# Negated row maxima to all partitions by a row in DRAM and a broadcast transfer

### Which function is being tuned?

```python
def _L0_attn_ref(query, Wq, bq, Wk, bk, Wv, bv, Wo, bo, conv_w, conv_b):
    b, s, e = query.shape
    h, dh = (H, DH)                       # 16 heads of 8
    Q = (query @ Wq.T + bq).reshape(b, s, h, dh).transpose(0, 2, 1, 3)
    ...
    scores = jnp.einsum('bhqd,bhkd->bhqk', Q, K) / np.sqrt(dh)
    x = scores.transpose(0, 2, 1, 3).reshape(b * s, h, s)
    x = lax.conv_general_dilated(x, conv_w, window_strides=(1,), padding=[(KS // 2, KS // 2)], dimension_numbers=('NCW', 'OIW', 'NCW'))
    x = x + conv_b[None, :, None]
    scores = x.reshape(b, s, h, s).transpose(0, 2, 1, 3)
    weights = jax.nn.softmax(scores, axis=-1)
    out = jnp.einsum('bhqk,bhkd->bqhd', weights, V).reshape(b, s, e)
    return out @ Wo.T + bo
```

### Which lines change?

For heads 1 to 15, `negmax` is written by a transfer to a row in DRAM (`shift_rows`), and a second transfer reads the row back into all 128 partitions of `shift`. So that four columns give 512 contiguous numbers of the row, the products for the maxima take as weights every fourth query of a block of 512. The products with the identity matrix, ScalarE's copies and their places in the ring of banks remain for head 0 only. `negmax` is worked out six tiles after the first products of its last candidate tile, which are tiles 10, 26, 42 and 58 of a head (22, 34, 46 and 60 in head 0), in place of tiles 21, 33, 49 and 57.

```diff
-NEGMAX_AT = [kt * NC + 1 for kt in (5, 8, 12, 14)]
+NEGMAX_AFTER = MAX_AFTER + 3
+NEGMAX_AT = {(h, s + NEGMAX_AFTER): (G % NT) // TPC for (h, s), G in MAX_AT.items() if G % TPC == TPC - 1}
...
-SHIFT_AT = tuple(s + 1 for s in NEGMAX_AT)
-RING = [item for s in range(TILES)
-        for item in [("tile", s)] + [("shift", c) for c in range(NC) if SHIFT_AT[c] == s]]
...
+    negmax_out, shift_in = sem("negmax_out"), [[sem(f"shift_in{par}{c}") for c in range(NC)] for par in range(2)]
...
-    def score_bank(par, kind, n):
-
-        return (par * len(RING) + RING.index((kind, n))) % SRING
-
-    def bank_before(par, kind, n, last):
-
-        q = RING.index((kind, n))
-        before = [(0, par, k) for k in reversed(RING[:q]) if not (last and k[0] == "shift")]
-        before += [(1, 1 - par, k) for k in reversed(RING)]
-        return next((back, *k) for back, p, k in before if score_bank(p, *k) == score_bank(par, kind, n))
+    q_tiles = q_hi[:, :].rearrange("k (c p j) -> k c j p", c=NC, j=TPC)
+    def score_bank(h, s):
+
+        return score_pv_ps[:, (h * TILES + s) % SRING, :]
...
+            def shift_row(g, c):
+
+                row = shift_rows[g, c * BANK:(c + 1) * BANK]
+                sp.wait_ge(negmax_ready, g * NC + c + 1)
+                sp.dma_start(row.rearrange("(p j) -> p j", j=TPC), negmax[:, c * TPC:(c + 1) * TPC]).then_inc(negmax_out, 16)
+                sp.wait_ge(negmax_out, 16 * ((g - 1) * NC + c + 1))
+                if g >= 2 and c == 0:
+                    sp.wait_ge(sub_done, (g - 1) * TILES)
+                sp.dma_start(shift[:, g % 2, c, :], row.partition_broadcast(P)).then_inc(shift_in[g % 2][c], 16)
+
+            def raw_load(q):
...
+            for g in range(1, H - 1):
+                for c in range(NC):
+                    shift_row(g, c)
+            sp.wait_ge(pool_step, pool_count(H - 1, "klo"))
+            raw_load(0)
+            raw_load(1)
+            for c in range(NC):
+                shift_row(H - 1, c)
+            for q in range(2, PREP_LOADS):
+                raw_load(q)
...
-                    mm = nc.tensor.matmul(banks[:, 2 * which + k, :], q_hi[:, t * P:(t + 1) * P],
+                    mm = nc.tensor.matmul(banks[:, 2 * which + k, :], q_tiles[:, t // TPC, t % TPC, :],
...
-            def wait_for_bank(h, par, kind, n, last):
-
-                back, k, m = bank_before(par, kind, n, last)
-                if h == 0 and back:
-                    pe.wait_ge(shift_ready, NC)
-                elif k == "shift":
-                    pe.wait_ge(shift_ready, (h - back + 1) * NC + m + 1)
-                else:
-                    pe.wait_ge(sub_done, (h - back) * TILES + m + 1)
-
-            def shift_tile(g, c, dst):
-
-                pe.wait_ge(negmax_ready, g * NC + c + 1)
+            def shift_tile(c, dst):
+
+                pe.wait_ge(negmax_ready, c + 1)
                 for j in range(TPC):
                     mm = nc.tensor.matmul(dst[:, j * P:(j + 1) * P], negmax[:, c * TPC + j, None].broadcast_to([P, P]), identb[:, :],
                                           start=True, stop=True)
                 mm.then_inc(shift_done, 1)
 
-            def score_tile(h, par, s, last):
+            def score_tile(h, par, s):
                 kt, c = divmod(s, NC)
                 ks, qs = slice(kt * P, (kt + 1) * P), slice(c * BANK, (c + 1) * BANK)
-                dst = score_pv_ps[:, score_bank(par, "tile", s), :]
-                wait_for_bank(h, par, "tile", s, last)
+                dst = score_bank(h, s)
+                if h or s >= SRING:
+                    pe.wait_ge(sub_done, h * TILES + s - SRING + 1)
+                elif s == 0:
+                    pe.wait_ge(shift_ready, NC)
...
-                    if s in SHIFT_AT and not last:
-                        c = SHIFT_AT.index(s)
-                        wait_for_bank(h, par, "shift", c, last)
-                        shift_tile(h + 1, c, score_pv_ps[:, score_bank(par, "shift", c), :])
...
-            def copy_shift(g, c, src):
-                act.wait_ge(shift_done, g * NC + c + 1)
-                if g >= 2 and c == 0:
-                    act.wait_ge(sub_done, (g - 1) * TILES)
-                nc.scalar.activation(shift[:, g % 2, c, :], src, ACT.Copy).then_inc(shift_ready, 1)
+            def copy_shift(c, src):
+                act.wait_ge(shift_done, c + 1)
+                nc.scalar.activation(shift[:, 0, c, :].rearrange("k (p j) -> k j p", j=TPC),
+                                     src.rearrange("k (j p) -> k j p", j=TPC), ACT.Copy).then_inc(shift_ready, 1)
 
             def negative_maximum(g, c):
 
                 act.wait_ge(max_ready, g * NT + (c + 1) * TPC)
                 if g:
                     act.wait_ge(pool_step, pool_count(g, "bias"))
-                    act.wait_ge(shift_done, (g - 1) * NC + c + 1)
+                if g == 1:
+                    act.wait_ge(shift_done, c + 1)
+                elif g:
+                    act.wait_ge(negmax_out, 16 * ((g - 2) * NC + c + 1))
...
-                    if s in NEGMAX_AT and not last:
-                        negative_maximum(h + 1, NEGMAX_AT.index(s))
-                    if s in SHIFT_AT and not last:
-                        c = SHIFT_AT.index(s)
-                        copy_shift(h + 1, c, score_pv_ps[:, score_bank(par, "shift", c), :])
+                    if (h, s) in NEGMAX_AT:
+                        negative_maximum(h + 1, NEGMAX_AT[h, s])
...
-                if kt == 0:
-                    dve.wait_ge(shift_ready, h * NC + c + 1)
+                if kt == 0 and h:
+                    dve.wait_ge(shift_in[par][c], 16 * ((h + par) // 2))
+                elif kt == 0:
+                    dve.wait_ge(shift_ready, c + 1)
```

More of the change, by code:

```diff
@@ L148, in build @@
             with ExitStack() as ctx:
-                attention(nc, *alloc(ctx), keep, attn, W_gate, W_up, W_down)
+                shift_rows = nc.dram_tensor("shift_rows", (H, S), BF16, kind="Internal").ap()
+                attention(nc, *alloc(ctx), keep, attn, W_gate, W_up, W_down, shift_rows)
         with ExitStack() as ctx:
@@ L323, in _, with attention @@
                 last.then_inc(v_done, 1)
-def attention(nc, sb, ps, sem, keep, attn, W_gate, W_up, W_down):
+def attention(nc, sb, ps, sem, keep, attn, W_gate, W_up, W_down, shift_rows):
     ident, identb, U = (keep[n] for n in ("ident", "identb", "U"))
@@ L379, in _ @@
         def _(sp):
-            sp.wait_ge(pool_step, pool_count(H - 1, "klo"))
-            for q in range(PREP_LOADS):
+            def shift_row(g, c):
[7 more added lines that the diff above has]
+            def raw_load(q):
                 i, es = q // 2, slice(q % 2 * NX // 2, (q % 2 + 1) * NX // 2)
@@ L514, in head @@
                 for s in range(TILES):
-                    score_tile(h, par, s, last)
+                    score_tile(h, par, s)
                     if (h, s) in MAX_AT:
@@ L537, in _ @@
             for c in range(NC):
-                shift_tile(0, c, score_pv_ps[:, c, :])
+                shift_tile(c, score_pv_ps[:, c, :])
             for h in range(H):
@@ L597, in _ @@
             for c in range(NC):
-                copy_shift(0, c, score_pv_ps[:, c, :])
+                copy_shift(c, score_pv_ps[:, c, :])
             for h in range(H):
@@ L620, in subtract @@
                 dve.wait_ge(score_done, h * TILES + s + 1)
-                nc.vector.tensor_tensor(probs[:, (h * NT + kt) % PRING, c, :], score_pv_ps[:, score_bank(par, "tile", s), :],
+                nc.vector.tensor_tensor(probs[:, (h * NT + kt) % PRING, c, :], score_bank(h, s),
                                         shift[:, par, c, :], ALU.add).then_inc(sub_done, 1)
```

### Where does the old version spend its time?

How to read it: one execution, slowest core, us unless ns; L and a number is a source line. 1 busy time by engine, 2 the same in 40 slices (tenths; PEclk the granted TensorE clock), 3 DMA queues, 4 the chain that set the end, 5 groups by cost and what they waited for, 6 DMA issues and landing times. The chain is left out here.

```text
span 1614.5 us, 24507 instructions
## 1 busy us (share of the span) xinstructions
PE 1501.1 (93%) x9037; PEld 663.7 (41%) x9037; DVE 1227.6 (76%) x2213; ACT 1078.3 (67%) x1258; POOL 553.3 (34%) x333
## 2 busy tenths in 40 slices
PE   6898999999999999999999999999999758899997
PEld 4333333333333333333333333333335435456665
DVE  5677888888788878788888878887878768855554
ACT  2676767776777677777767777777767444466564
POOL 0751523425060606152442516060100014455554
PEclk9899999999999999999999999999999869999999
DMA  2000000000000000000000000000103000000000
GB/s 37 1 1 1 1 1 1 0 1 1 1 1 1 1 1 1 1 1 1 1 1 1 1 1 1 1 1 0 53 1 105 1 1 1 1 8 1 7 7 7
DMA packets 11320, 10.18 MB, mean 6 GB/s; under 512 B 3272, under 2 KB 8144, under 8 KB 11216
## 3 DMA queue, kind: packets, MB, share of 16 engines
q1 hardware_dynamic: 11216, 8.82, 2.1%
HBM read 7.77 MB, written 1.05 MB: 5 GB/s over the span
## 5 line engine op out<-in xcount | busy, mean ns | idle before, releaser
L621 DVE TENSOR_TENSOR probs<-score_pv_ps,shift 128x512 f32<-128x512 f32 x1024 | 671.9, 687 | 234.1 <-PE score_pv_ps L485 233.3
L585 ACT ACTIVATE probs<-probs,cb 128x1024 f32<-128x1024 f32 x512 | 588.3, 1149 | 202.2 <-DVE probs L621 194.5
L483 PE MATMUL score_pv_ps<-q_hi,kc_hi 128*128 128x512 f16 x1024 | 389.8, 381 | 14.0 <-DVE probs L621 12.3
L484 PE MATMUL score_pv_ps<-q_lo,kc_hi 128*128 128x512 f16 x1024 | 388.1, 379 | 0.0
L485 PE MATMUL score_pv_ps<-q_hi,kc_lo 128*128 128x512 f16 x1024 | 388.1, 379 | 0.0
L550 ACT ACTIVATE dif_abs<-max_ps 128x1024 f32<-128x1024 f32 x248 | 251.6, 1015 | 127.5 <-PE max_ps L434 125.9
L610 DVE CUSTOM_DVE_ANT_0 dif_abs<-max_ps,dif_abs 128x1024 f32<-128x1024 f32 x248 | 301.2, 1214 | 0.8 <-ACT dif_abs L550 0.7
L495 PE MATMUL score_pv_ps<-probs,vpad 128*32 128x512 f32 x2048 | 246.8, 599 | 2.0 <-ACT probs L585 2.0
L419 POOL COPY cb<-cb_all 128x2 f32<-128x2 f32 x15 | 2.8, 186 | 673.5 <-ACT probs L585 673.5
L483 PEld LDWEIGHTS score_pv_ps<-q_hi,kc_hi 128*128 128x128 f16 x1024 | 99.7, 97 | 237.9 <-DVE probs L621 103.8
L741 POOL TENSOR_TENSOR a_lo<-a,a_hi 128x512 f16<-128x512 f32 x128 | 148.1, 1163 | 136.0 <-ACT a_hi L804 129.1
(11 more groups left out here) (194 smaller groups left out, 1523.2 us busy)
## 6 DMA issues: line engine op xcount, KB each, us to landing
kc_scratch<-L_ffn_W_down SPq DMA_DIRECT2D x2, 1024.0 KB, 5.3
x<-L_attn_query SPq DMA_DIRECT2D x4, 256.0 KB, 4.9
out<-x SPq DMA_DIRECT2D x16, 64.0 KB, 1.7
taps_all<-L_attn_conv_w SPq DMA_DIRECT2D x8, 3.0 KB, 2.4
w_raw<-L_attn_Wq SPq DMA_DIRECT2D x1, 64.0 KB
w_raw<-L_attn_Wk SPq DMA_DIRECT2D x1, 64.0 KB
w_raw<-L_attn_Wv SPq DMA_DIRECT2D x1, 64.0 KB
w_raw<-L_attn_Wo SPq DMA_DIRECT2D x1, 64.0 KB
```

The source lines that it names most:

```text
L483: nc.tensor.matmul(dst, kc_hi[:, par, ks], q_hi[:, qs], start=True, stop=False)
L484: nc.tensor.matmul(dst, kc_hi[:, par, ks], q_lo[:, qs], start=False, stop=False)
L585: nc.scalar.activation(two, two, ACT.Exp, bias=cb[:, par, 0:1], scale=1.0 / SQD).then_inc(exp_done, 1)
L621: nc.vector.tensor_tensor(probs[:, (h * NT + kt) % PRING, c, :], score_pv_ps[:, score_bank(par, "tile", s), :], shift[:, par, c, :], ALU.a ...
```

### What were the times without the change?

| | |
|---|---|
| median of 3 runs | 1613.82 us (1613.28 to 1615.76) |
| profiled execution: own time, span | 1616.3 us, 1614.5 us |
| granted TensorE clock, mean | 0.98 of full speed |
| busy share of the span | PE 93%, DVE 76%, ACT 67%, POOL 34% |
| 500 to 600 us | PE 95.89 us, DVE 81.22 us, ACT 73.00 us busy, clock 1.00 |
| score subtraction, L621 DVE | x1024, 671.9 us busy, mean 687 ns |
| exponential, L585 ACT | x512, 588.3 us busy, mean 1149 ns |
| score products, L483 to L485 PE | x1024 each, 380 ns each with overlap |

### What happened to the run time?

Run time went down by 3.2%.

The changed kernel took 1562.26 us (median of 4 runs, 1560.1 to 1567.52) beside 1613.55 us before (median of 4): a ratio of 0.9684, interval 0.9662 to 0.9706, or 51 us. The profiled execution of the changed kernel has a span of 1560.1 us and a mean granted clock of 0.98, as before.

A forecast was written before the change was run, and what follows sets the result against it. The prediction took attention to be bound by TensorE's stream of products (busy 95.9%). Gains of 13.2 us for the stream and 3 us for the ring slots, with nothing for the copies, made 16 us: 1598 us, between 1583 and 1611.

The forecast's parts named there:

- The stream of the products with the identity matrix: In attention, removing 60 groups of four products with the negated maxima, 0.22 us each, saves 13.2 us on the path.
- The wait ahead of these products: TensorE's 18.6 us wait before the groups mostly stays, since the next score tile takes the bank and awaits the same subtraction.
- The place that each group takes in the ring of three banks: Each removed group frees a slot, so the second tile behind may start one subtraction earlier: 3 us gained in all.
- ScalarE's copies count as nothing: The removed copies' 35 us leave ScalarE, which does not set the pace in attention, so no gain is counted.
- The transfers come in time, with little to spare: A head's last row, leaving at tile 58, takes 8.7 us of the 10.5 us before tile 67's subtraction needs it.
- The slower outcome that the prediction named: Two transfers take about 14 us, delaying head-opening subtractions 3.5 us in 15 heads: 52 us lost, 1650 us; slower, chance 0.13.
- Weights at a stride of four elements: The candidate products' strided weight loads hide in the 0.2 us of the product before, at no expected cost.

### Why was the prediction wrong?

The forecast was 1598 us, between 1583 and 1611, as a gain of 16 us; the change made 1613.55 us into 1562.26, a gain of 51. The direction was right and the size was not. The main cause of the gain is waiting that went with the products and copies, not their work: with all of them kept, no transfer added, and only the places of the negated maxima and of the products in the program and the numbering of the banks moved, the kernel before fell from 1612.3 (timed beside it) to 1574.5 us, 38 of the 51 us. From the start of the first score tile to the start of the last subtraction, the traces divide the gain so:

| step | attention, us | gain |
|---|---|---|
| kernel before | 1199.5 | |
| ring of banks counted on from head to head | 1184.7 | 14.8 |
| and no wait at the four groups of products of a head | 1160.5 | 24.1 |
| changed kernel: groups and copies gone, transfers in | 1149.2 | 11.3 |

Point by point:

- **The stream of the products with the identity matrix, 60 groups of 0.22 us or 13.2 us: right.** With such products alone put back into the changed kernel, the intervals behind tiles 22, 34, 50 and 58 grew from 1.08 to 1.30 us, 0.89 us a head, 13.4 us in 15 heads. The last line of the table is 2 us less, because head 1, for which a transfer came late (below), took 2.3 us longer than the others.
- **The wait ahead of these products, 18.6 us, "mostly stays": this step failed.** It went, and it had cost 26 us. The prediction took the profile's word that a subtraction on VectorE ended it, and reasoned that the next score tile, taking over the bank, would wait for the same subtraction. In the trace before, that subtraction (tile 32 of head 6) ended at about 569.0 us, and the products started at 569.69, 0.14 us behind the end of the negated maxima on ScalarE (569.26 to 569.55). These came behind an absolute value of 1.0 us that ScalarE had been given first. With the negated maxima moved ahead of it, the products started 0.58 us earlier. Three of the four groups of a head had this wait: 45 times 0.58 us are 26 us, of which the table measures 24. Heads 1 to 13 became shorter by the full 1.74 us each, from 73.97 to 72.23; head 0 became 0.3 us longer instead, and its cause is open. The 18.6 us are the idle time that the trace lists, 0.42 us each for 44 groups, and the distance of the starts gives 0.58. In the changed kernel the next score tile does take the bank and wait for that subtraction, as the prediction says, but by then it has ended: the tile follows at 1.08 us, the length of the products between.
- **The place that each group takes in the ring of three banks, estimated at 3 us: mis-sized.** In the kernel before with the negated maxima earlier at two of the four groups, 0.33 of the 0.58 us came back there, as the tile behind the group had to wait for a later subtraction; that kernel took 1605.8 us instead of the 1596 that I expected. With this place alone put back into the changed kernel (two tiles behind each of the four points wait for one subtraction more), three of the four points cost 0.55 us each and the kernel took 1589.3 us, 27 more, of which 25 in attention. So behind the 0.58 us stood a second cause, which alone still held 0.33 of them; the change takes both.
- **The restart of the ring: not seen.** The prediction did not ask what happens to the bank numbers where one head meets the next. With 68 places a head and a numbering by parity, tile 0 of every even head had the bank of the tile right before it and came 1.02 us late. That alone, counted on instead, took the kernel from 1612.2 to 1598.6 us. About half of it is a second effect: at 1 us later, VectorE's copy to `U` fell under a GpSimd operation and lasted 1.60 us instead of 0.31, in heads 2, 4, 6, 8, 10 and 12. In head 6 the operation ran from 537.23 to 539.20 us, and the copy from 537.69 to 539.29; with the ring counted on the copy, from 532.36 to 532.68, was over before the operation began and met only a GpSimd copy that ran from 532.30 to 532.59. The Trainium skill, "SBUF — State Buffer", section "SBUF: two separate sides", says that a copy of VectorE in a two-port mode and a GpSimd instruction lock each other out of a shared pair of ports, for the whole instruction of whichever started first. The trace agrees: both copies ended 0.09 us behind the GpSimd instruction under which they had started, and the copies to `U` that met none, in the last heads, lasted 0.24 us. No run here isolates the port.
- **ScalarE's copies count as nothing: right.** But ScalarE did hold TensorE up, by the order in which it gave the negated maxima (above). The kernel before with all copies but without the waits kept TensorE busy for 799.3 of 800 us, like the changed kernel, with ScalarE at 607.5 us for 589.7. A head lasted 72.23 us in it, and the same in the changed kernel with the products put back and no copies.
- **The transfers come in time, with little to spare: right for 58 of 60, and by luck.** A quarter row needed 2.8 and 3.9 us in the median, 6.7 together, for the 8.7 that the prediction took from other loads. But the time for it was not the 10.5 us of nine tiles either. ScalarE gave the last negated maxima of head 6 only 2.9 us after TensorE had begun tile 58, and from the first transfer's issue to the subtraction of tile 67 there were 8.0 us. Two errors cancelled: transfers of 8.7 us would have come 0.7 us late in every head.

```profile
579.30 0.32 SPq L378 DMA_DIRECT2D shift_rows<-negmax  x1
581.86 0.32 SPq L382 DMA_DIRECT2D shift<-shift_rows  x1
```

This row landed at 586.0, and the subtraction started at 587.3; in heads 1 to 13 the last row had 0.6 to 1.4 us to spare. In head 0, where the negated maxima come at tile 60, the row was issued at 152.2, landed at 159.0 and missed, and in head 14, which is shorter, there were 7.2 us and it missed as well:

```profile
159.03 0.69 DVE L626 TENSOR_TENSOR probs<-score_pv_ps,shift 128x512 f32<-128x512 f32 x1 [2.02 <-DMA shift<-shift_rows]
...
1157.29 0.69 DVE L626 TENSOR_TENSOR probs<-score_pv_ps,shift 128x512 f32<-128x512 f32 x1 [1.04 <-DMA shift<-shift_rows]
```

Head 1, which begins so and in which the copy to `U` lasts 1.79 us once more, takes 73.65 us instead of 71.34. The slower outcome that the prediction named, two transfers of 14 us and a wait of 3.5 us in each head, would have needed transfers twice as long as they were.
- **Weights at a stride of four elements: right.** The load takes longer, as the view of L434 before and of L449 after shows (min/median/max ns), and hides in the product before it: the distances of the starts of the products did not grow.

```profile
L434 PEld LDWEIGHTS max_ps<-pair_dif,q_hi x496: 95/98/147, 49.2 to 1191.4; 128*128 128x128 f16 x166
```

```profile
L449 PEld LDWEIGHTS max_ps<-pair_dif,q_hi x496: 111/113/152, 47.2 to 1142.5; 128*128 128x128 f16 x166
```

### What carries over to other kernels?

Before taking over a wait's named releaser into a sum, compare its end with the start of the waiter. If it ended well before, look for another semaphore that the waiter needs, and for the next wait behind that one. A group of small instructions costs its stream plus the handshakes and buffer slots it brings into a ring. Here the stream was 13 us and the rest 38, and the rest could be had back by three edits: the producer two tiles earlier, the consumer at a place where the engines are not behind, and the ring's numbering carried on from one round to the next. Where the numbering of a ring starts anew after a number of items that is no multiple of its buffers, check which item shares a buffer with its direct predecessor. When a transfer has to come in time, count from the moment its source is really written to the moment its reader really starts, and not from one engine's tile to the same engine's. Print the intervals of a repeated step by their place in the round: losses that an average hides stand out.

### What did the runs show of the hardware that was not expected?

A copy of 128 by 144 float32 on VectorE lasted 0.24 us beside no GpSimd instruction, 0.31 us where it started 0.06 us into a GpSimd copy of 0.29 us, and 1.60 us where it started 0.46 us into a GpSimd operation of 1.97 us. So a shift of 1 us in time cost 1.3 us more. A weight load of 128 columns of float16 at a stride of four elements took 113 ns for 98 ns contiguous. A broadcast of 1 KB from DRAM to 128 partitions landed in 3.9 us in the median, and the write of 1 KB before it in 2.8; the two together took 6.5 to 7.4 us, but for one row with 9.7.
